# Products of a tile of zeros in TensorE's waits: start of the first attention, ends of stages, one for each head of the second attention

## The chip, the cores and the metric

The kernel runs on the 8 cores of one Trainium2 chip, as one program on each core. Two cores share one batch of four; each works on all 512 tokens of its batch in the first layer and on two tiles of 128 queries in the second. The cores don't exchange data. The time is that of the slowest core, in microseconds (us) of the device. Each core has TensorE (matrix products, written to PSUM), VectorE (DVE), ScalarE (ACT), GpSimd (POOL) and SyncE (SP), which only issues transfers here.

## What is computed

Two decoder layers on x of shape 4 x 512 x 128, each of self-attention, cross-attention and a mixture of experts, every one behind a layernorm without weights and added to x:

```python
x = x + _L0_attn_ref(_layernorm(x), ...)             # 16 heads of 64, l2-normed q and k, 2 null keys, ALiBi, causal
x = x + _L0_xattn_ref(_layernorm(x), ctx_1024, ...)  # 8 heads of 16 over 77 context rows, biases
x = x + _L0_ffn_ref(_layernorm(x), ...)              # 160 experts of 64, top 8 by sigmoid, and a shared one
x = x + _L1_attn_ref(_layernorm(x), ...)             # 16 heads of 8, causal
x = x + _L1_xattn_ref(ctx_1024, ctx_1024, _layernorm(x), mask, ...)  # 16 heads of 8 over 77 context rows
x = x + _L1_ffn_ref(_layernorm(x), ...)              # 8 experts of 256, top 2, clipped swiglu
```

All of it is float32. The tile of zeros that this case is about takes no part in it.

## The kernel before

The program is six stages, one after the other, each a block in which the five engines have their own instruction lists and wait for each other by semaphores. At the end of a block all engines drain and meet in a barrier; then the next stage starts. Every stage starts with a layernorm of x on VectorE, with its square root on GpSimd (`layernorm_vector`, L273, `layernorm_pool`, L298), and its result is transposed by TensorE (the outputs at L774, L1240, L1243, L1505, L1954, L2077).

`keep_busy(k, pe, bank, times)` (L254) issues so many products of `nothing`, a 128x128 bf16 tile of zeros, with itself read four times over (512 columns), into a PSUM bank that nobody needs at that moment. They wait for nothing and nobody waits for them. The kernel before has them at the start of each stage: 18 and 7 in the first attention, 12 in the first cross attention and 8 in the second, 14 and 6 in the first experts, 14 and 2 in the second attention, 9 and 4 in the second experts.

The first attention (`stage_attention_0`, L332) projects q, k and v in split float32 (four tiles of tokens, L790), norms them, transposes q and k of a pair of heads (`prepare_q`, `prepare_k`, L811), multiplies scores (L840), and VectorE adds the bias (L718), ScalarE takes the exponential (L601), GpSimd divides by the sums (L487, `normalize`). TensorE transposes the probabilities of head h in three parts (`transpose_probs`, L849) into a ring of three banks; ScalarE and VectorE copy them out (L609, L732); then values (L870) and the output product (L878). The pairs overlap: scores of pair g+1 go between transposes of pair g. VectorE adds the result to x (L766).

`cross_attention` (L941) serves both cross attentions, with 4 tiles of queries in the first and 2 in the second. Its work comes in four units u of eight heads, each in two halves a: scores (L1178, L1185), maximum and difference on VectorE (L1046, L1047), exponential on ScalarE (L1091), transposes (`transpose_probs`, L1195), copy by ScalarE (L1099), values (L1205), copy (L1106), back to tokens (`to_tokens`, L1215), scaling on VectorE (L1057), `turn` (L1225), copy (L1113) and `project` (L1233), whose output VectorE adds to x (L1065). In the second one (`masked`) ScalarE and GpSimd also prepare the last stage's weights.

The second attention (`stage_attention_1`, L1667) runs over 16 heads: scores of head h+2 (L1907), transposes of head h (L1922), with the maximum on VectorE (L1785), the exponential on ScalarE (L1842) and copies by both (L1849, L1799). Every four heads there is a new q and k product (L1898, L1895) with its preparation on VectorE (L1769, L1776), and values (L1936), which go back to tokens (L1948). The end is a transpose (L1991), a product (L1995) and an add (L1824).

The last stage (`stage_experts_1`, L2000) computes gates, picks the top two by a chain of small VectorE operations (L2194 to L2216), and meanwhile and afterwards multiplies sixteen units of 128 hidden channels.

## Time and profile before

| | us |
|---|---|
| median of 3 runs | 408.24 |
| the runs | 405.31 to 408.75 |
| the profiled execution | 408.83 |
| its span on the slowest core (5) | 407.1 |
| the spans of the 8 cores | 402.3 to 407.1 |

The span goes from a core's first to its last instruction. A row of the timeline gives the start, the duration of a group of like instructions, engine, line, operation, output and inputs, shapes, how many, and in brackets the idle time of the engine before it with what ended it.
### The profile page before, as it was taken

What the parts mean: (1) busy time and instruction counts of PE and PEld (TensorE: products, weight loads), DVE (VectorE), ACT (ScalarE), POOL (GpSimd) and SP (SyncE); (2) the same over time, 40 slices, a digit from 0 to 9 for tenths busy, and PEclk for the clock granted to TensorE, in tenths of its full rate; (3) what the DMA queues carried; (4) which work ended last, traced back from release to release, by engine and by line L of the source; (5) the groups of instructions that cost most, each with busy time, mean ns of one, the idle gap of its engine ahead of it and who ended that gap; (6) DMA issues with size and microseconds to landing.
All of it is one profiled execution on the core that took longest, in us unless ns stands there. A gap on an engine that the chain in (4) does not pass through costs nothing. (4 is left out here: it accounts for less than half of the span.)

```text
span 407.1 us, 6717 instructions; the slowest of 8 cores (402.3 to 407.1 us)
## 1 busy us (share of the span) xinstructions
PE 364.0 (89%) x2146; PEld 247.4 (61%) x2146; DVE 271.3 (67%) x707; ACT 265.5 (65%) x568; POOL 220.7 (54%) x270
## 2 busy tenths in 40 slices
PE   8886799999889888999999999999877797988995
PEld 3665556665674536767777777755355564454795
DVE  3897687788217568598866666683578773735765
ACT  3797777887113727999889889862357674773552
POOL 4401988855207842589998888797220000880433
PEclk9998999999998989999999999999888989998599
DMA  6630000000000031622332331110540000000000
GB/s 144 133 86 2 1 2 0 2 2 0 2 0 2 2 101 46 162 76 60 101 103 65 92 105 37 42 53 0 180 129 2 0 2 0 2 2 0 1 2 13
DMA packets 28498, 17.86 MB, mean 44 GB/s; under 512 B 3560, under 2 KB 27568, under 8 KB 28464
## 3 DMA queue, kind: packets, MB, share of 16 engines
q1 hardware_dynamic: 28464, 17.44, 16.0%
q8 instruction: 17, 0.28, 0.4%
q14 instruction: 17, 0.14, 0.1%
HBM read 17.30 MB, written 0.13 MB: 43 GB/s over the span
## 5 line engine op out<-in xcount | busy, mean ns | idle before, releaser
L1589 ACT ACTIVATE f_act_h<-ps 128x512 f32<-128x512 f32 x80 | 47.3, 600 | 12.7 <-PE ps L251 10.2
L1605 DVE TENSOR_TENSOR f_hid<-f_act_h,ps 128x512 f32<-128x512 f32 x80 | 50.7, 677 | 4.0 <-PE ps L1484 4.0
L1452 POOL TENSOR_TENSOR f_hl<-f_hid,f_hh 128x512 fp32r<-128x512 f32 x39 | 50.9, 1308 | 2.6 <-ACT f_hh L1561 2.6
L1609 DVE TENSOR_TENSOR f_hl<-f_hid,f_hh 128x512 fp32r<-128x512 f32 x34 | 32.9, 967 | 26.8 <-ACT f_hh L1561 26.2
L1561 ACT ACTIVATE f_hh<-f_hid 128x512 fp32r<-128x512 f32 x73 | 46.0, 632 | 6.0 <-DVE f_hid L1605 6.0
L487 POOL TENSOR_SCALAR a_prob<-a_prob,a_rsum 128x130 f32<-128x130 f32 (+3 forms) x64 | 35.8, 576 | 17.0 <-DVE a_rsum L725 17.0
L1444 POOL TENSOR_TENSOR f_gl<-f_raw_g,f_gh 128x512 fp32r<-128x512 f32 x20 | 30.1, 1504 | 17.3 <-ACT f_gh L1545 17.2
L601 ACT ACTIVATE a_prob<-a_sc,a_nmax 128x130 f32<-128x130 f32 (+3 forms) x64 | 35.4, 556 | 6.2 <-DVE a_nmax L718 6.1
L301 POOL TENSOR_TENSOR ln_rstd<-ln_var_eps,mhalf 128x4 f32<-128x4 f32 (+1 forms) x6 | 5.5, 918 | 53.6 <-DVE ln_var_eps L288 51.9
L718 DVE CUSTOM_DVE_ANT_0 a_sc<-ps,a_bias 128x130 f32<-128x130 f32 (+3 forms) x64 | 28.1, 487 | 8.8 <-PE ps L840 5.4
L257 PE MATMUL ps<-nothing 128*128 128x512 bf16 x94 | 30.5, 488 | 3.8 <-PEq L1011 1.4
L249 PE MATMUL ps<-f_hh,f_dh 128*128 128x512 f32 x73 | 32.7, 448 | 0.0
L249 PE MATMUL ps<-f_xh,f_gh 128*128 128x512 f32 x80 | 32.4, 405 | 0.2 <-POOL f_gl L1444 0.2
L1448 POOL TENSOR_TENSOR f_dl<-f_raw_d,f_dh 128x512 fp32r<-128x512 f32 x20 | 27.9, 1397 | 7.1 <-ACT f_dh L1552 7.1
L250 PE MATMUL ps<-f_xh,f_gl 128*128 128x512 f32 x80 | 31.6, 395 | 0.0
L251 PE MATMUL ps<-f_xl,f_gh 128*128 128x512 f32 x80 | 31.6, 394 | 0.0
L732 DVE COPY a_pt<-ps 128x384 f32<-128x384 f32 (+1 forms) x40 | 22.3, 578 | 13.3 <-PE ps L849 13.3
L251 PE MATMUL ps<-f_hl,f_dh 128*128 128x512 f32 x73 | 28.8, 394 | 0.0
L250 PE MATMUL ps<-f_hh,f_dl 128*128 128x512 f32 x73 | 28.6, 391 | 0.0
L849 PE MATMUL ps<-ident,a_prob 128*128 128x128 f32 x160 | 23.0, 281 | 3.8 <-POOL a_prob L487 2.3
L849 PEld LDWEIGHTS ps<-ident,a_prob 128*128 128x128 f32 x160 | 17.2, 141 | 13.2 <-issue 6.3
L840 PE MATMUL ps<-a_kT,a_qT 64*128 64x130 f32 (+4 forms) x160 | 23.2, 413 | 1.3 <-DVE a_nmax L718 1.3
(336 smaller groups left out, 891.9 us busy)
## 6 DMA issues: line engine op xcount, KB each, us to landing
f_raw_g<-in_expert_gates SPq DMA_DIRECT2D x20, 256.0 KB, 3.5
f_raw_d<-in_expert_downs SPq DMA_DIRECT2D x20, 256.0 KB, 3.1
f_dense<-in_dense_pairs SPq DMA_DIRECT2D x4, 768.0 KB, 8.3
a_qn<-in_L_attn_w_q SPq DMA_DIRECT2D x1, 512.0 KB, 6.7
a_kn<-in_L_attn_w_kv SPq DMA_DIRECT2D x1, 512.0 KB, 8.8
a_vv<-in_L_attn_w_kv SPq DMA_DIRECT2D x1, 512.0 KB, 10.1
a_wo<-in_L_attn_w_out SPq DMA_DIRECT2D x1, 512.0 KB, 5.8
x_resid<-in_x SPq DMA_DIRECT2D x1, 256.0 KB, 3.5
```

The source lines that it names most:

```text
L249: pe.matmul(out, lh, rh, start=start, stop=False, skip_group_check=skip)
L250: pe.matmul(out, ll, rh, start=False, stop=False, skip_group_check=skip)
L251: return pe.matmul(out, lh, rl, start=False, stop=stop, skip_group_check=skip)
L257: pe.matmul(k.bank(bank), k.nothing[:], k.nothing[:].unsqueeze(1).to_broadcast([P, 4, P]), start=True, stop=True)
L487: last = pool.tensor_scalar(prob[:, g % 2, e, i, 0:keys(i)], prob[:, g % 2, e, i, 0:keys(i)], rsum[:, g % 2, e, i:i + 1], 0.0, ALU.mult, A ...
L601: act.activation(prob[:, g % 2, e, i, 0:keys(i)], sc[e][i][:], ACT.Exp, scale=-1.0, bias=nmax[:, g % 2, e, i:i + 1], accum_out=sums[:, g % ...
L849: last = pe.transpose(ps[:, bank, at:at + P], prob[:, h // 2 % 2, h % 2, i, NULLS + kt * P:NULLS + (kt + 1) * P], k.ident[:])
L1452: pool.tensor_tensor(hl[w % R][:], hid[w % R][:], hh[w % R][:].bitcast(F32), ALU.subtract).then_inc(s["hl_odd"], 1)
L1561: act.activation(hh[w % R][:], hid[w % R][:], ACT.Copy).then_inc(s["hh_done"], 1)
L1589: act.activation(act_h[w % RA][:], k.bank(HB[w % len(HB)]), ACT.Silu).then_inc(s["act_done"], 1)
L1605: v.tensor_tensor(hid[w % R][:], act_h[w % RA][:], k.bank(CB[w % len(CB)]), ALU.mult).then_inc(s["hid_done"], 1)
L1609: v.tensor_tensor(hl[w % R][:], hid[w % R][:], hh[w % R][:].bitcast(F32), ALU.subtract).then_inc(s["hl_even"], 1)
```

## The change

Products of the tile of zeros are added at these places: in the first attention after the projection (8, once three of the four value tiles are copied), after the transposes of the null keys (6), between the q and k transposes of the first two pairs (2 each), ahead of the first scores (3), and ahead of the probability transposes of heads 0 to 3 (3 each); at the end of both attentions and both cross attentions (4 each); in the waits between the last steps of the cross attentions (2, 3, 3) and of the second attention (3, 3, 2); ahead of the first probability transposes of a cross attention (3), and ahead of each further one in the second cross attention (1 each); and ahead of each head's transposes in the second attention (1 each). At the start of the cross attentions the products fall from 12 to 7 and from 8 to 6. Two waits change their place: in `transpose_probs` of the first attention the wait for the bank now comes ahead of that for the normalized head, and in that of the cross attention the wait for the copied bank ahead of that for the exponential.

```diff
--- before.py
+++ after.py
@@ -790,6 +790,8 @@
                             last = split_product(pe, product(t, j)[:, cols], (xh[:, tok], xl[:, tok]),
                                                  (wqkv[j][0][:, cols], wqkv[j][1][:, cols]))
                         last.then_inc(s["projected"], 1)
+                pe.wait_ge(s["v_free"], NT - 1)
+                keep_busy(k, pe, 0, 8)
                 for taken_out in ("q_free", "k_free", "v_free"):
                     pe.wait_ge(s[taken_out], NT)
                 pe.wait_ge(s["nk_norm"], 3)
@@ -797,6 +799,7 @@
                              k.ident[0:H0 * NULLS, 0:H0 * NULLS])
                 pe.transpose(ps[:, OB, 32:32 + H0 * NULLS], null_raw[:, 1, :, :].rearrange("p e d -> p (e d)"),
                              k.ident[0:H0 * NULLS, 0:H0 * NULLS]).then_inc(s["nT"], 1)
+                keep_busy(k, pe, 0, 6)
 
                 def ring_bank(kind, index):
 
@@ -841,9 +844,11 @@
                     last.then_inc(s["score"], 1)
 
                 def transpose_probs(h, n):
+                    bank, at = ring_bank("abc"[n], h), 0
                     if n == 0:
+                        if h < 4:
+                            keep_busy(k, pe, bank, 3)
                         pe.wait_ge(s["normalized"], h + 1)
-                    bank, at = ring_bank("abc"[n], h), 0
                     for kt in GROUPS[n]:
                         for i in range(kt, NT):
                             last = pe.transpose(ps[:, bank, at:at + P], prob[:, h // 2 % 2, h % 2, i, NULLS + kt * P:NULLS + (kt + 1) * P],
@@ -881,7 +886,9 @@
 
                 for g in range(2):
                     prepare_q(g)
+                    keep_busy(k, pe, 0, 2)
                     prepare_k(g)
+                keep_busy(k, pe, 0, 3)
                 pe.wait_ge(s["nk_out"], 1)
                 for n in range(3):
                     score(0, n)
@@ -935,6 +942,7 @@
                 for t in range(NT):
                     pe.matmul(ps[:, YB, t * P:(t + 1) * P], pn[:, t * P:(t + 1) * P], nw[:], start=False, stop=False, skip_group_check=True)
                 project(PAIRS - 1).then_inc(s["y_tok"], 1)
+                keep_busy(k, pe, 2, 4)
     k.n_ln += 1
 
 
@@ -1188,9 +1196,10 @@
 
                 def transpose_probs(u, a):
                     n = 2 * u + a
-                    pe.wait_ge(s["exp_done"], n + 1)
                     if n >= 2:
                         pe.wait_ge(s["pt_evac"], n - 1)
+                    keep_busy(k, pe, T[a], 3 if n == 0 else 1 if masked else 0)
+                    pe.wait_ge(s["exp_done"], n + 1)
                     for j in range(4):
                         last = pe.transpose(ps[0:KC, T[a], j * P:(j + 1) * P], pr[u][:, 4 * a + j, :], k.ident[:])
                     last.then_inc(s["ptr"], 1)
@@ -1235,7 +1244,7 @@
                 def query(g):
                     pe.matmul(query_slot(g), c.wt[:, 0, :], of_tiles(zT, g), start=True, stop=True).then_inc(s["q_done"], 1)
 
-                keep_busy(k, pe, 0, 12 if tiles == NT else 8)
+                keep_busy(k, pe, 0, 7 if tiles == NT else 6)
                 pe.wait_ge(s["z_first"], 1)
                 pe.transpose(ps[:, Z[0], 0:P], k.z[:, 0, :], k.ident[:]).then_inc(s["zTr"], 1)
                 pe.wait_ge(k.z_ready, k.n_ln + 1)
@@ -1280,10 +1289,14 @@
                 values(3)
                 if tiles == U:
                     turn(2)
+                keep_busy(k, pe, T[0], 2)
                 to_tokens(3)
                 project(tiles - 2)
+                keep_busy(k, pe, T[0], 3)
                 turn(tiles - 1)
+                keep_busy(k, pe, T[0], 3)
                 project(tiles - 1)
+                keep_busy(k, pe, T[0], 4)
     k.n_ln += 1
 
 
@@ -1915,6 +1928,7 @@
                     if n == 0 and h >= 2:
                         pe.wait_ge(s["pt_a"], h - 1)
                     if n == 0:
+                        keep_busy(k, pe, PB + h % 2, 1)
                         pe.wait_ge(s["exp_done"], h * NQ + NQ)
                     at = 0
                     for kt in range(SHARED_KT, KEYS[1] // P) if n else range(SHARED_KT):
@@ -1985,15 +1999,19 @@
                     if h % 4 == 1 and h > 1:
                         values(h // 4 - 1)
                 values(G - 1)
+                keep_busy(k, pe, PB, 3)
                 to_tokens(G - 1)
+                keep_busy(k, pe, PB, 3)
                 pe.wait_ge(s["o_scaled"], G)
                 for t in range(NQ):
                     last = pe.transpose(ps[:, SB, t * P:(t + 1) * P], osc[:, t, :, :].rearrange("p h e -> p (h e)"), k.ident[:])
                 last.then_inc(s["oscTr"], 1)
+                keep_busy(k, pe, PB, 2)
                 pe.wait_ge(s["osc_out"], 1)
                 for t in range(NQ):
                     last = pe.matmul(ps[:, SB + 1, t * P:(t + 1) * P], oscT[:, t * P:(t + 1) * P], k.wo1[:], start=True, stop=True)
                 last.then_inc(s["y_done"], 1)
+                keep_busy(k, pe, PB, 4)
     k.n_ln += 1
```

## Rows read from the trace of the kernel before

**Rows 1.** The page: busy tenths of TensorE and its granted clock in 40 slices.
```profile
PE   8886799999889888999999999999877797988995
...
PEclk9998999999998989999999999999888989998599
```

**Rows 2.** Clock and span of the cores, best and worst of the eight.
```profile
core 2: 402.3 us, clock 0.969
...
core 5: 407.1 us, clock 0.951
```

**Rows 3.** Stages of core 5: us, busy by engine, clock, DMA share, GB/s.
```profile
121.63:145.42 23.79, 20.53 (x160) 12.22 (x161) 14.90 (x53) 11.64 (x31) 17.31 (x29) 0.93 0.01 1
...
288.44:345.97 57.53, 45.65 (x317) 29.97 (x317) 39.48 (x132) 34.59 (x66) 4.88 (x10) 0.88 0.18 56
345.97:367.22 21.25, 17.62 (x152) 10.30 (x153) 11.41 (x39) 14.64 (x35) 16.66 (x15) 1.00 0.01 2
367.22:407.10 39.88, 34.12 (x197) 26.92 (x197) 25.36 (x80) 17.14 (x45) 12.35 (x17) 0.80 0.01 4
```

**Rows 4.** The same, core 0: both cross attentions and the second attention.
```profile
122.82:145.71 22.89, 18.84 (x160) 11.52 (x161) 14.78 (x52) 11.57 (x31) 17.33 (x29) 1.00 0.01 1
287.96:342.18 54.22, 40.09 (x317) 26.45 (x317) 39.20 (x132) 33.73 (x66) 4.89 (x10) 0.99 0.21 59
342.18:365.93 23.75, 20.12 (x153) 11.39 (x154) 11.41 (x40) 14.57 (x35) 16.69 (x15) 0.86 0.01 2
```

**Rows 5.** The same, core 2: last stage.
```profile
366.30:402.25 35.95, 30.08 (x197) 23.62 (x197) 27.24 (x80) 17.00 (x45) 12.75 (x17) 0.94 0.02 5
```

**Rows 6.** The same, core 5: the long low stretch of the last stage.
```profile
377.80:388.00 10.20, 10.20 (x42) 8.22 (x40) 6.43 (x16) 5.62 (x16) 4.32 (x6) 0.50 0.01 2
```

**Rows 7.** Products of zeros: core 5's (min/median/max ns), timelines core 5, 0.
```profile
L257 PE MATMUL ps<-nothing x94: 376/380/634, 1.2 to 371.7; 128*128 128x512 bf16 x94
...
346.44 1.89 PE L257 MATMUL ps<-nothing 128*128 128x512 bf16 x8
...
343.08 2.34 PE L257 MATMUL ps<-nothing 128*128 128x512 bf16 x5
```

**Rows 8.** Timeline of TensorE, core 5, first attention.
```profile
36.74 1.69 PE L840 MATMUL ps<-a_kT,a_qT 64*128 64x130 f32 x16
...
46.03 0.98 PE L849 MATMUL ps<-ident,a_prob 128*128 128x128 f32 x7
...
50.38 0.55 PE L849 MATMUL ps<-ident,a_prob 128*128 128x128 f32 x3 [0.99 <-DVE a_pt L732]
...
53.34 0.98 PE L849 MATMUL ps<-ident,a_prob 128*128 128x128 f32 x7 [0.79 <-POOL a_prob L487]
```

**Rows 9.** Timeline of VectorE, core 5: its first copy of head 0's probabilities.
```profile
47.05 0.56 DVE L732 COPY a_pt<-ps 128x384 f32<-128x384 f32 x1 [2.13 <-PE ps L849]
```

**Rows 10.** Timeline of VectorE, core 5: end of the first attention.
```profile
120.56 0.69 DVE L766 TENSOR_TENSOR x_resid<-x_resid,ps 128x512 f32<-128x512 f32 x1 [7.79 <-PE ps L878]
```

**Rows 11.** Timeline, core 5: first probability transposes of the first cross attention.
```profile
131.46 1.10 PE L1195 MATMUL ps<-ident,x_pr 128*77 128x128 f32 x8
...
132.16 0.59 ACT L1099 ACTIVATE x_pT<-ps 77x512 f32<-77x512 f32 x1 [0.98 <-PE ps L1195]
```

**Rows 12.** Timeline, core 5: end of the second cross attention.
```profile
366.01 0.49 PE L1233 MATMUL ps<-x_wo,x_oT 128*128 128x128 f32 x2 [0.37 <-ACT x_oT L1113]
366.54 0.29 DVE L1065 TENSOR_TENSOR x_query<-x_query,ps 128x128 f32<-128x128 f32 x1 [1.09 <-PE ps L1233]
367.22 0.49 DVE L279 BATCH_NORM_STATS2 ln_stats<-x_query 128x6 f32<-128x128 f32 x2 [0.39 <-PEq L1011]
```

**Rows 13.** Timeline of VectorE, core 0, second attention.
```profile
319.49 0.69 DVE L1785 CUSTOM_DVE_ANT_0 a_sc<-ps,a_mask 128x512 f32<-128x512 f32 x1 [0.24 <-PE ps L1907]
```

**Rows 14.** Timeline, core 5: start of the last stage.
```profile
369.03 0.60 DVE L291 TENSOR_SCALAR ln_out<-x_query,ln_mean_var,ln_rstd 128x128 f32<-128x128 f32 x2 [0.83 <-POOL ln_rstd L301]
...
370.74 0.49 PE L2077 MATMUL ps<-ident,ln_out 128*128 128x128 f32 x2
```

## The prediction

> **What bounds the kernel now.** I read the views from coarse to fine. First the page's clock row: TensorE's granted clock is whole in most of the run and falls in a slice near the tenth part, in two near the third part, in several between 0.7 and 0.85 of the span and near the end [rows 1]. Then the clock and span of each core: of eight cores doing the same program the best took 402.3 us at a mean clock of 0.969, the worst 407.1 us at 0.951 [rows 2]. So the cores differ by the clock, and the time is that of the unluckiest. Then I cut the slowest core at the first TensorE instruction of each stage and read busy time and clock of each stage [rows 3], and set the same stages of other cores beside it. There lies what the change can win. The first cross attention took 23.79 us at clock 0.93 on core 5 and 22.89 us at 1.00 on core 0 [rows 3, 4]: 0.9 us. The second attention took 57.53 us at 0.88 against 54.22 us at 0.99: 3.3 us. The second cross attention took 21.25 us on core 5 at 1.00 and 23.75 us on core 0 at 0.86: 2.5 us that core 5 doesn't lose. The last stage took 39.88 us at 0.80 against 35.95 us at 0.94 on core 2 [rows 3, 5]: 3.9 us, nearly all in one stretch of 10.2 us at a clock of 0.50 (1.2 GHz) in which TensorE is busy without a gap [rows 6].
>
> These differences have to be held against what the added products cost. A stage here is a chain in which TensorE, ScalarE and VectorE hand each other short pieces: TensorE is busy 45.65 of the second attention's 57.53 us and 17.62 of the second cross attention's 21.25. A product that runs in a wait costs nothing; one that runs where TensorE goes straight on delays everybody behind it.
>
> **Price of one product.** Eight of them took 1.89 us on core 5 at the whole clock; the last one's tail of 0.38 us taken off, one starts every (1.89 - 0.38) / 7 = 0.215 us. Five took 2.34 us on core 0 at the low clock: (2.34 - 0.63) / 4 = 0.43 us each [rows 7]. (380 and 634 ns are the middle and the longest of the 94.)
>
> **The first attention.** Between the last projection and the first scores 8 + 6 + 2 + 2 + 3 products are added. The 8 and the 6 fit into waits (the last value copy, then the norms). The last 3 stand ahead of the scores at 36.74, which follow the key transposes without a wait [rows 8]: 3 x 0.215 = 0.65 us, less what the transposes before them gain if they no longer run at the low clock. Bounds 0 and 0.65; I take 0.3. Then 3 products stand ahead of the probability transposes of heads 0 to 3. Head 0's transposes start at 46.03 right behind the scores, with no idle time in front [rows 8], and VectorE has been waiting 2.13 us for them [rows 9]: 0.65 us in full. Head 1's products come ahead of two waits for emptied banks, the second of 0.99 us at 50.38 [rows 8], which swallow them: 0. Head 2's transposes wait 0.79 us at 53.34 for GpSimd's normalization [rows 8]: 0. Head 3's follow other transposes straight on, as head 0's did, and from 60 us TensorE has no gap left: 0.65. Bounds 0 and 4 x 0.65 = 2.6; taken 1.3. The 4 products at the very end run beside VectorE's add of 0.69 us [rows 10], 4 x 0.215 = 0.86: 0.15. Moving the bank wait ahead of the wait for the normalized head, and the new wait for the third value copy, cost nothing: what is queued behind them needs later events of the same engines. Sum +1.75. No DMA is moved or added.
>
> **The first cross attention.** With the clock whole at its start it gains the 0.9 us above. Its first products fall from 12 to 7, which gains nothing more, since the layernorm ends later than they do at the whole clock. The 3 ahead of the first probability transposes stand between scores and transposes that run without a gap, and ScalarE sits idle 0.98 us for them [rows 11]: +0.65. Later additions (2, 3 and 3) fit into waits but for about 0.1. The 4 at the end are the dear ones. The stage ends with an add of 0.29 us on VectorE, begun 0.04 us after the last product, and 0.39 us after it the next stage starts [rows 12] (read in the other cross attention, which runs the same code). TensorE's last product ends at 366.50, VectorE's add at 366.83: 0.33 us of cover for 0.86 us: +0.55. Sum -0.9 + 0.65 + 0.1 + 0.55 = +0.4.
>
> **First experts.** Nothing is changed inside; 0. Its start is at the low clock too, but the layernorm sets its beginning.
>
> **The second attention.** Four low stretches cost core 5 3.3 us. Two of them come before the first of the per-head products, so I count half as saved: -1.65 (bounds 0 and 3.3). The sixteen single products cost between 0 and 16 x 0.215 = 3.4 us. In the clean stage on core 0 the busiest engine is TensorE with 40.09 of 54.22 us, VectorE has 39.20 [rows 4]; so no engine is full. Where VectorE waits for the scores that come right behind a head's transposes, as the 0.24 us at 319.49 [rows 13], a product ahead is paid; I count that for five of the sixteen heads, 5 x 0.215. I take 1.0. The end (3, 3, 2 products) fits into waits; the last 4 meet an add whose length lies between the two shown, estimated +0.35. Sum -0.3.
>
> **The second cross attention.** Core 5 ran it at the whole clock, so nothing is won there. The 3 ahead of unit 0's transposes cost 0.65 as before; the seven single ones between 0 and 7 x 0.215 = 1.5, taken 0.5 (ScalarE, which also prepares weights here, is busy 14.64 of 21.25 us [rows 3], and its copies wait for the transposes); waits at the end 0.1; the last 4 +0.55. Sum +1.8. A core like core 0 pays the same 1.8 and gets 2.5 back.
>
> **The last stage.** Its 9 first products run at the low clock and hold up the first transposes: the layernorm is done at 369.03 + 0.60 = 369.63, they start at 370.74 [rows 14]. Warm from the stage before, 9 x 0.215 us are over long before: -1.1. The long low stretch from 377.8 follows the routing arithmetic, where the change puts nothing: 0 (bounds 0 and -3.9).
>
> **Sum on core 5:** 1.75 + 0.4 + 0 - 0.3 + 1.8 - 1.1 = +2.55, so 407.1 becomes 409.65 us. The profiled execution itself took 408.83 us, 1.7 more than its span and 0.6 above the median of 408.24. Put on the median: 408.24 + 2.55 = **410.8 us**.
>
> By a rule of the Trainium skill ("TensorE: Matmul & The Clock Gate", Part 1) the ramp penalty is under 1% of a typical kernel's span. By that sentence the change could win at most 4 us. The rows say that low clock costs core 5 0.9 + 3.3 + 3.9 + 1.1 = 9.2 us, 2.3% [rows 3 to 5, 14], so the trace disagrees; but only 3.65 us of it lie where the change adds products.
>
> **Rivals.** (1) *Nothing is hidden.* The single products ahead of each head all lie on the chain through TensorE, ScalarE and VectorE: second attention +2.4 more, second cross attention +1.0, head 1 of the first attention +0.65: 414.9 us. For it: in the second half of the second attention the three engines follow each other closely. Against: TensorE idles 14 of 54 us there [rows 4]. It decides from the third quarter of the 3.4 us on. Chance 0.2. (2) *The products are mostly hidden and the slowest core loses its late stretch.* The five groups that I charged in mid stage (1.3 + 0.65 + 1.0 + 0.65 + 0.5 = 4.1 us) shrink to 1, and the clock in the last stage holds through the routing on every core, as it did on core 2 [rows 5]: -3.1 - 3.9 gives 403.8 us. Against: nothing is added at that place, and one core of eight is enough to set the time. Chance 0.2. (3) *Only the late stretch goes*, since a stage that begins earlier relative to the clock's changes meets them elsewhere: 406.9 us, chance 0.1. (4) *The change doesn't do what it says*: the clock falls at the stage starts all the same and the products then cost 0.43 us each. The gains of 0.9 + 1.65 + 1.1 = 3.65 us are gone, and two of the four ends cost 0.86 more each: about 416 us, chance 0.05; the products of rows 7 brought the clock back wherever they ran on, which speaks against it. The forecast keeps 0.45.
>
> **Numbers.** About 1% is what a measurement of this kernel can tell from no change: 404.2 and 412.3 us. Faster: 0.16 of (2) and 0.01 of (3) = 0.17. Slower: 0.17 of (1), 0.04 of (4) and 0.08 of the forecast's spread = 0.29. Same: 0.54. The forecast's own range is 408 to 413.5. The range of 404 to 415 takes in (1), (3) and the edge of (2).
>
> **What would show it.** The clock by stage: the first cross attention and both later ones near 1.00, its start without the low stretch; the last stage's first transposes about 2.5 us after its start instead of 3.5. Stage lengths on a clean core: first cross attention 24.1, second attention 55.6 with no low stretch, second cross attention 23.0. TensorE instead of VectorE last at the ends of four stages. A last stage of about 39 us on the slowest core and 35 on others. I am wrong if the second attention or a cross attention on a clean core is no longer than before (products hidden), or if the last stage's long stretch is gone on all cores.

## The result and the profile after

The changed kernel takes 410.25 us (median of 18 runs) beside 408.23 us for the kernel before: ratio 1.0049, 95% interval 1.0037 to 1.0062. By the 1% of the prediction that is no change, 0.55 us under the forecast of 410.8; the small difference is a real one, on the slower side. In three of these 18 runs (and in one of the kernel before) the cores of one die ran slower, as happens with any kernel; the ratios, and the medians of the experiments below, leave such runs out (here that gives 410.09 and 408.21 us). Each experiment is given as a ratio to the kernel before, run beside it on the same chip.

The profiled execution took 410.09 us. Its clock and span of each core, against [rows 2]:

```profile
core 0: 403.6 us, clock 0.996
...
core 4: 408.4 us, clock 0.977
```

The change does what it says: the mean granted clock of the eight cores was between 0.951 and 0.970 and is now between 0.977 and 0.996. The time did not fall. Busy time and clock by stage of the slowest core, against [rows 3] (columns: stretch, length, busy and count of TensorE, of its weight loads, VectorE, ScalarE, GpSimd, clock, DMA share, GB/s):

```profile
0.00:122.75 122.75, 115.12 (x745) 75.09 (x745) 81.16 (x249) 78.08 (x189) 59.78 (x118) 1.00 0.17 31
122.75:146.93 24.18, 20.64 (x171) 12.23 (x172) 14.84 (x53) 11.60 (x31) 17.34 (x29) 1.00 0.00 1
146.93:289.93 143.00, 136.44 (x614) 94.97 (x615) 99.01 (x158) 109.17 (x204) 110.01 (x81) 1.00 0.29 74
289.93:346.51 56.58, 47.62 (x344) 30.48 (x345) 39.42 (x131) 34.18 (x66) 4.89 (x10) 0.94 0.21 57
346.51:369.62 23.11, 21.30 (x172) 12.10 (x173) 11.50 (x39) 14.72 (x35) 16.66 (x15) 1.00 0.00 1
369.62:408.38 38.76, 32.61 (x197) 26.17 (x197) 25.35 (x80) 17.10 (x45) 12.40 (x17) 0.84 0.02 4
```

and of core 0, which has no low stretch at all before its last microseconds, against [rows 4]:

```profile
122.81:146.99 24.18, 20.64 (x170) 12.24 (x171) 14.84 (x53) 11.58 (x31) 17.29 (x29) 1.00 0.00 1
290.01:345.25 55.24, 44.82 (x344) 28.90 (x345) 39.41 (x131) 33.93 (x66) 4.89 (x10) 1.00 0.19 58
345.25:368.36 23.11, 21.31 (x173) 12.11 (x173) 11.49 (x40) 14.72 (x35) 16.64 (x15) 1.00 0.00 1
368.36:403.59 35.23, 28.83 (x197) 22.90 (x197) 27.23 (x80) 16.97 (x45) 12.74 (x17) 0.96 0.02 5
```

Slowest core against slowest core, stage by stage. The pair of profiles differs by 1.3 us, the medians by 2.0, so that one profile is a rough guide to the sum:

| stage | before, core 5 | after, core 4 | measured | predicted |
|---|---|---|---|---|
| first attention | 121.63 | 122.75 | +1.12 | +1.75 |
| first cross attention | 23.79 | 24.18 | +0.39 | +0.4 |
| first experts | 143.02 | 143.00 | 0 | 0 |
| second attention | 57.53 | 56.58 | -0.95 | -0.3 |
| second cross attention | 21.25 | 23.11 | +1.86 | +1.8 |
| last stage | 39.88 | 38.76 | -1.12 | -1.1 |
| span | 407.1 | 408.4 | +1.3 | +2.55 |

The late low stretch is still there on cores 2, 3, 4 and 7 (here core 4's, against [rows 6]), and TensorE waits three times just ahead of it. At the stage's start the transposes now come 2.46 us after it (369.62 to 372.08), not 3.5:

```profile
379.20:389.40 10.20, 10.20 (x41) 8.05 (x39) 6.59 (x17) 5.49 (x16) 4.34 (x6) 0.50 0.00 1
...
372.08 0.44 PE L2095 MATMUL ps<-ident,ln_out 128*128 128x128 f32 x2 [0.36 <-DVE ln_out L291]
...
376.10 0.39 PE L249 MATMUL ps<-f_xh,f_wh 128*128 128x256 f32 x1 [0.21 <-DVE f_gate L2196]
377.44 0.38 PE L249 MATMUL ps<-f_xh,f_wh 128*128 128x256 f32 x1 [0.72 <-ACT f_val L2172]
378.44 0.28 PE L2119 MATMUL ps<-ident_bf,f_parts 128*24 128x128 bf16 x2 [0.38 <-DVE f_parts L2234]
```

The end of the second cross attention, against [rows 12]: the add starts at 368.38 and ends at 368.67, the four products run on to 369.20, 0.53 us longer, and the next stage starts 0.42 us behind them. TensorE is now last.

```profile
367.95 0.39 PE L1242 MATMUL ps<-x_wo,x_oT 128*128 128x128 f32 x2
368.17 1.03 PE L257 MATMUL ps<-nothing 128*128 128x512 bf16 x4
368.38 0.29 DVE L1073 TENSOR_TENSOR x_query<-x_query,ps 128x128 f32<-128x128 f32 x1 [1.12 <-PE ps L1242]
369.62 2.10 PE L257 MATMUL ps<-nothing 128*128 128x512 bf16 x9 [0.42 <-PEq L1019]
```

The first attention, core 5 after against core 5 before [rows 8] (TensorE; the first two rows are those of before, its first q transposes and its first values). The three products ahead of the scores and the three ahead of head 0's transposes lie between instructions that otherwise run without a gap:

```profile
32.84 0.97 PE L811 MATMUL ps<-ident,a_qn 128*128 128x128 f32 x4 [1.54 <-DVE a_qn L441]
...
57.53 1.73 PE L870 MATMUL ps<-a_pt,a_vv 128*64 128x512 f32 x8
...
32.24 0.66 PE L814 MATMUL ps<-ident,a_qn 128*128 128x128 f32 x4
...
35.40 0.60 PE L814 MATMUL ps<-ident,a_kn 128*128 128x128 f32 x4
35.84 0.81 PE L257 MATMUL ps<-nothing 128*128 128x512 bf16 x3
36.58 1.69 PE L843 MATMUL ps<-a_kT,a_qT 64*128 64x130 f32 x16
...
45.86 0.82 PE L257 MATMUL ps<-nothing 128*128 128x512 bf16 x3
46.52 0.93 PE L854 MATMUL ps<-ident,a_prob 128*128 128x128 f32 x7
...
58.62 1.73 PE L875 MATMUL ps<-a_pt,a_vv 128*64 128x512 f32 x8
```

Cut at these rows: from the first q transposes (32.84 before, 32.24 after) to the scores 3.90 before and 4.34 after, +0.44; on to head 0's transposes 9.29 and 9.94, +0.65; on to the first values (57.53 before) 11.50 and 12.10, +0.60, which is head 3; from there to the end of the stage 64.10 and 64.53, +0.43. That is +2.12.

One thing is new. In the first experts a core with the whole clock ends its 14 products 3.2 us after the stage's start, and TensorE then waits for the layernorm. On core 5 the last step of that layernorm, four operations of VectorE, takes 1.12 us; on cores 0 and 1 it takes 2.1 us, beside a subtraction of GpSimd that runs at the same time. The long step itself is not new: core 5 of before had it too (2.07 us), but its 14 products ran 4.87 us, at the low clock at first, and left a wait of only 0.53 us. In order: core 5 of before, then core 5, core 0 and core 1 of after.

```profile
148.70 2.07 DVE L291 TENSOR_SCALAR ln_out<-x_resid,ln_mean_var,ln_rstd 128x128 f32<-128x128 f32 x4 [1.14 <-POOL ln_rstd L301]
150.82 0.66 PE L1505 MATMUL ps<-ident,ln_out 128*128 128x128 f32 x4 [0.53 <-DVE ln_out L291]
...
150.71 1.12 DVE L291 TENSOR_SCALAR ln_out<-x_resid,ln_mean_var,ln_rstd 128x128 f32<-128x128 f32 x4 [1.14 <-POOL ln_rstd L301]
151.88 0.66 PE L1518 MATMUL ps<-ident,ln_out 128*128 128x128 f32 x4 [1.27 <-DVE ln_out L291]
152.39 1.27 POOL L1457 TENSOR_TENSOR f_gl<-f_raw_g,f_gh 128x512 fp32r<-128x512 f32 x1 [1.72 <-ACT f_gh L1558]
...
150.27 2.10 DVE L291 TENSOR_SCALAR ln_out<-x_resid,ln_mean_var,ln_rstd 128x128 f32<-128x128 f32 x4 [1.14 <-POOL ln_rstd L301]
151.02 1.26 POOL L1457 TENSOR_TENSOR f_gl<-f_raw_g,f_gh 128x512 fp32r<-128x512 f32 x1 [0.79 <-ACT f_gh L1558]
152.42 0.66 PE L1518 MATMUL ps<-ident,ln_out 128*128 128x128 f32 x4 [2.25 <-DVE ln_out L291]
...
152.20 0.90 PE L1518 MATMUL ps<-ident,ln_out 128*128 128x128 f32 x4 [2.22 <-DVE ln_out L291]
152.90 2.77 PE L257 MATMUL ps<-nothing 128*128 128x512 bf16 x6
```

The stage takes 142.03 us on core 5, 143.02 on core 0, and 144.24 on core 1, where behind the wait of 2.22 us the clock falls and the next six products take 2.77 instead of 1.46 us. Cores 1, 2 and 7 have this stretch; cores 0, 4 and 6 have not, though core 0 waits as long (2.25 us). A wait of this length lets the clock fall on some cores and not on others.

### The profile page after: what moved, and what is told of

The parts are those of the page before. It is cut to its first block and busy times, and to the rows that moved or that the text cites. A ratio compares the mean times of both kernels' runs of the same rounds, so it can differ in the third digit from the quotient of the medians.

```text
span 408.4 us, 6883 instructions; the slowest of 8 cores (403.0 to 408.4 us)
## 1 busy us (share of the span) xinstructions
PE 373.7 (92%) x2241; PEld 251.0 (61%) x2241; DVE 271.3 (66%) x707; ACT 264.9 (65%) x568; POOL 221.1 (54%) x270
## 5 line engine op out<-in xcount | busy, mean ns | idle before, releaser
L257 PE MATMUL ps<-nothing 128*128 128x512 bf16 x189 | 55.2, 411 | 3.2 <-DVE nothing L646 1.2
L257 PEld LDWEIGHTS ps<-nothing 128*128 128x128 bf16 x189 | 18.8, 104 | 25.7 <-issue 14.0
```

The costliest lines, as they stand in the source:

```text
L257: pe.matmul(k.bank(bank), k.nothing[:], k.nothing[:].unsqueeze(1).to_broadcast([P, 4, P]), start=True, stop=True)
```

## The experiments

Theory A: each term of the sum is what the prediction says, the low clock is what is left on the slowest core, and the two can be separated: paid products taken out, unfilled waits filled. The rivals: the paid products are what holds the clock, or the middle of the stages hides them. All lengths of stages are from one profile each; on cores at the whole clock they agree within 0.1 us, but for the first experts with their two lengths of the layernorm. The length of the first attention is read from the q transposes on where it matters, since the arrival of the weights ahead of them differs between runs.

### No products at the end of four stages

The same line goes in the first and the second attention and in `cross_attention`, which both cross attentions run:

```diff
                 project(tiles - 1)
-                keep_busy(k, pe, T[0], 4)
```

> The changed kernel without the four products of zeros at the very end of the first attention, both cross attentions and the second attention; everything else stays. Theory (the last barrier arrival is TensorE's, and the products beyond the cover of the last add are paid): on a core whose clock is whole the first attention 122.9 -> 122.75, first cross attention 24.18 -> 23.65, second attention 55.24 -> 54.85, second cross attention 23.11 -> 22.6, so the slowest core 1.6 us less and the time about 408.6 us, VectorE last at each of the four ends again. Rival (these products bridge the layernorm, and without them the clock falls at the start of the next stage): low stretches of 3.4 us appear at 123, 147, 345 or 368 us, and each gives back 0.5 to 1.1 us in the stage that follows, so that the time stays at 409.5 to 411.

407.94 us, ratio 0.9972 (0.9942 to 1.0001). Core 0:

```profile
123.74:147.36 23.62, 19.77 (x166) 11.92 (x167) 14.85 (x53) 11.59 (x31) 17.30 (x29) 1.00 0.00 1
292.00:346.80 54.80, 43.97 (x340) 28.56 (x341) 39.41 (x131) 33.93 (x66) 4.88 (x10) 1.00 0.19 59
346.80:369.35 22.55, 20.45 (x168) 11.78 (x169) 11.50 (x39) 14.72 (x35) 16.65 (x15) 1.00 0.00 1
```

The ends cost 24.18 - 23.62 = 0.56, 55.24 - 54.80 = 0.44 and 23.11 - 22.55 = 0.56 us: the three terms of 0.55, 0.35 and 0.55. At the end of the first attention the next stage starts 0.38 us after the add again, and not 0.56: 0.18 us (0.15). The rival's stretches at 123 us did come on three cores (1, 3 and 7), and the first cross attention took 23.62 us there too: the clock was low while TensorE had little but products of zeros to do ahead of the layernorm, and gave nothing back. By the ratios the kernel is 3.1 us faster than the changed one, and the four ends account for 1.7 of it; the late stretch was on one core here instead of four, which may be part of the rest.

### No single products ahead of the heads

```diff
                     if n == 0:
-                        keep_busy(k, pe, PB + h % 2, 1)
                         pe.wait_ge(s["exp_done"], h * NQ + NQ)
...
-                    keep_busy(k, pe, T[a], 3 if n == 0 else 1 if masked else 0)
+                    keep_busy(k, pe, T[a], 3 if n == 0 else 0)
```

> The changed kernel without the single product ahead of each head in the second attention and without the seven single ones in the second cross attention. Theory (five of sixteen and about two of seven lie on the chain): second attention on a core at the whole clock 55.24 -> about 54.5 (between 54.2 and 54.9), second cross attention 23.11 -> 22.6, time about 409.0 us if no clock falls. Rival 1, all of them paid: 55.24 -> 51.8 and 23.11 -> 21.6. Rival 2, all hidden in waits: both stages unchanged within 0.1 us. Rival 3, they hold the clock: low stretches of 3.4 us come back between 300 and 345 us and the second attention is as long as before (56.7 us) or longer on those cores.

410.29 us, ratio 1.0023 (0.9985 to 1.0061). Core 1 (second attention, second cross attention), then core 2:

```profile
289.95:344.60 54.65, 42.40 (x328) 27.42 (x328) 39.20 (x131) 33.79 (x66) 4.88 (x10) 1.00 0.20 59
344.60:367.14 22.54, 20.16 (x165) 11.30 (x165) 11.51 (x39) 14.68 (x35) 16.66 (x15) 1.00 0.00 1
...
292.03:348.36 56.33, 46.30 (x328) 30.28 (x329) 39.57 (x131) 34.46 (x66) 4.89 (x10) 0.91 0.17 57
```

At the whole clock the sixteen products cost 55.24 - 54.65 = 0.59 us (the worth of 2.7 of them, not 5) and the seven 0.57. Neither all paid nor all hidden. But the third rival is also true in part. Five of eight cores show low stretches in the second attention here (three in the changed kernel), and on four of the five the stage takes 56.2 to 56.3 us. Those near 290 and 302 us also come where the single products are in place. Those near 326 us, on three cores here, don't: in the eight kernels of this case that have the single products (64 cores) no low stretch begins between 305 and 345 us. So they hold the clock there. Whether they give back all they cost can't be told from the time: 1.0023 against 1.0049, with intervals that overlap.

### Heads 1 and 2 alone, nothing ahead of the cross attentions' first transposes

```diff
                     if n == 0:
-                        if h < 4:
+                        if h in (1, 2):
                             keep_busy(k, pe, bank, 3)
...
-                    keep_busy(k, pe, T[a], 3 if n == 0 else 1 if masked else 0)
+                    keep_busy(k, pe, T[a], 1 if masked and n else 0)
```

> The changed kernel with the three products ahead of a head's probability transposes in the first attention kept for heads 1 and 2 alone (heads 0 and 3 lose theirs), and without the three ahead of the first transposes of both cross attentions. Theory (heads 0 and 3 pay 0.65 us each, heads 1 and 2 pay nothing, the cross attentions 0.65 each, all at the whole clock): first attention 122.9 -> 121.6, first cross attention 24.18 -> 23.5, second cross attention 23.11 -> 22.45; time about 407.7 us. Rival (they are hidden or made up for later in the stage, since VectorE and ScalarE set the middle of it): the three stages stay within 0.2 us of the changed kernel.

407.82 us, ratio 0.9974 (0.9948 to 1.0001). The first attention as a whole did not come down to the 121.6 us expected (122.1 to 125.1), since its projection ends about 1 us later here than in the changed kernel; so it is read piece by piece. The first cross attention took 23.61 us (-0.57), the second 22.50 (-0.61), 0.65 expected of each. In the first attention the stretch from the scores to head 0's transposes is 9.28 us on core 2, as before (9.29); from there to the transposes at 53.51 us, behind the products of heads 1 and 2, it is 46.19 to 53.51 = 7.32, as before 46.03 to 53.34 = 7.31: heads 1 and 2 pay nothing. And from head 0's transposes to the first values it is 57.70 - 46.19 = 11.51, as before: head 3's 0.6 is gone too. The rival falls.

### The last stage's waits filled, with ten products and with six

```diff
                     if w == SPREAD:
+                        keep_busy(k, pe, YB, 4)
                     hidden(w)
                     if w == SPREAD:
+                        keep_busy(k, pe, YB, 6)
                         combine_parts()
```

> The changed kernel with four more products of zeros ahead of the last hidden product before the routing results are taken and six ahead of the products that spread them, in the last stage (and in it alone). Theory (the late low stretch near 378 us follows a TensorE wait for the routing arithmetic, and filling that wait keeps the clock): no core has a low stretch after 376 us, the last stage takes 35.2 to 35.8 us on all eight cores, the slowest core is near 405.5 us of span and the time 406.8 us. Rival 1 (the stretch comes from somewhere else): four of eight cores still have it, 37.3 and 38.8 us. Rival 2 (the ten products lie on the chain): all cores take 35.2 + 2.1 = 37.3 us or more and nothing is won on the slowest beyond 1.5 us.

409.57 us, ratio 1.0021 (0.9996 to 1.0045). Then sized to the three waits of the profile after (0.21, 0.72, 0.38 us):

```diff
+                        if w == SPREAD:
+                            keep_busy(k, pe, YB, 1)
                         pe.wait_ge(s["g_out"], w - 1)
...
+                        if w == SPREAD:
+                            keep_busy(k, pe, YB, 3)
                         pe.wait_ge(s["v_out"], w - 1)
...
                     if w == SPREAD:
+                        keep_busy(k, pe, YB, 2)
                         combine_parts()
```

> The changed kernel with six more products of zeros in the last stage, sized to its three waits there (0.21, 0.72 and 0.38 us of idle TensorE): one ahead of the last gate product before the routing results, three ahead of its value product, two ahead of the products that spread the routing. Theory (the late low stretch follows from these waits; ten products held the clock but 1.1 us of them lay on the chain): last stage 35.2 to 35.4 us on all eight cores, no low stretch after 376 us. Rival (only the surplus products, which shift everything by 1.1 us, kept the clock): low stretches of 6.8 or 10.2 us near 378 us on some cores, last stage 37.3 or 38.8 us there.

408.53 us, ratio 0.9988 (0.9969 to 1.0007). Ten products on core 3, then six on core 0:

```profile
371.22:407.55 36.33, 30.95 (x207) 23.88 (x207) 27.66 (x80) 16.86 (x45) 12.58 (x17) 0.98 0.02 5
...
371.34:406.59 35.25, 30.10 (x203) 23.33 (x203) 27.26 (x80) 17.00 (x45) 12.77 (x17) 0.98 0.02 5
```

In both kernels all eight cores lie within 0.05 us of these lengths and none has a late stretch. Ten hold the clock and cost 1.1 us on every core; six, in the waits, hold it and cost nothing. The ten products therefore won less in their stage than expected (36.3, not 35.2 to 35.8), and the time of 409.57 us missed the 406.8 by more than that: the rest lies in stages that this experiment does not touch. That the late stretch follows TensorE's waits for the routing is shown by the six, which fill these waits and nothing else.

### The new wait in the first experts: two repairs apart

First the cause, GpSimd's subtraction:

```diff
                 layernorm_pool(k, pool)
+                pool.wait_ge(k.z_ready, k.n_ln + 1)
                 gate_low(0)
```

> The changed kernel with one wait more: in the first expert stage GpSimd starts its first subtraction of gate weights (1.27 us) only once the stage's layernorm is finished. Theory (in the profile of the changed kernel one of VectorE's four last layernorm operations takes 1.3 instead of 0.34 us on the cores where this subtraction runs beside it; that makes the stage 143.0 instead of 142.05 us, and with the low clock that follows TensorE's wait of 2.2 us 144.2): all four operations take 0.34 us, the stage takes 142.05 us on all eight cores and no core has a low stretch near 153 us; slowest core 1 to 2 us less, about 409 us. Rival (the three lengths 142.05, 143.0 and 144.2 come from the transfers of the weights, which the subtraction only follows): the stage still has lengths a full us apart on different cores.

Then the wait itself:

```diff
-                keep_busy(k, pe, HB[2], 14)
+                keep_busy(k, pe, HB[2], 20)
                 pe.wait_ge(k.z_ready, k.n_ln + 1)
```

> The changed kernel with 20 instead of 14 products of zeros at the start of the first expert stage. Theory (at the whole clock 14 of them end after 3.0 us, TensorE then waits 1.3 or 2.2 us for the layernorm, and the clock falls behind the 2.2 us on some cores): 20 of them end after 4.3 us, ahead of the layernorm at 4.45 or 5.43 us, cost nothing, and no core has a low stretch near 153 us; the stage takes 142.05 or 143.0 us, never 144.2. Rival (the low stretch near 153 us comes from something else): some of the cores still show it, with 144.2 us.

Each did what was expected in its stage. With GpSimd's wait the four operations take 343, 344 and 346 ns (shortest, middle, longest), and the stage 142.14 to 142.17 us on all eight cores; with 20 products one operation still takes 1305 ns, the stage takes 142.06 to 142.08 or 143.00 to 143.05 us, never 144.2, and in neither has a core a low stretch near 153 us. The rows: the layernorm step of core 2 and the first cross attention and first experts of core 3 with GpSimd's wait, then the layernorm step and the 20 products of core 2 in the other kernel:

```profile
L291 DVE TENSOR_SCALAR ln_out<-x_resid,ln_mean_var,ln_rstd x4: 343/344/346, 151.2 to 152.0; 128x128 f32<-128x128 f32 x4
...
123.88:150.32 26.44, 23.48 (x170) 13.71 (x171) 15.16 (x52) 11.43 (x31) 17.29 (x29) 0.87 0.00 1
150.33:292.50 142.17, 136.45 (x615) 94.97 (x615) 99.03 (x158) 109.18 (x204) 110.05 (x81) 1.00 0.26 75
...
L291 DVE TENSOR_SCALAR ln_out<-x_resid,ln_mean_var,ln_rstd x4: 335/344/1305, 151.6 to 153.3; 128x128 f32<-128x128 f32 x4
148.31 4.48 PE L257 MATMUL ps<-nothing 128*128 128x512 bf16 x20 [0.42 <-PEq L1019]
```

Yet neither kernel got faster: 412.28 us (ratio 1.0070, 1.0039 to 1.0101; five runs) and 411.16 us (1.0058, 1.0037 to 1.0079; four runs). I had expected about 409 of the first. Against the changed kernel (1.0049, 1.0037 to 1.0062) neither is clearly slower. The slowest core of either profile has the late stretch, with a last stage of 38.8 us, but so has that of the changed kernel. What it has more is elsewhere: with GpSimd's wait, core 3 took 26.44 us for the first cross attention, with a low stretch of 6.8 us from 129.1 us on, and with either repair the first attention is over 1.1 to 1.4 us later. The edits touch neither stage. The late stretch itself is on three of eight cores with GpSimd's wait and on six with 20 products, against four in the changed kernel.

### Both the wait of GpSimd and the six late products

> The changed kernel with two repairs at once: GpSimd's wait in the first expert stage, and the one, three and two products in the last stage. Each alone gave 412.3 and 408.5 us. Theory (the wait alone lost only because more cores then met the late low stretch, which the products in the last stage take away): first experts 142.15 us and last stage 35.2 us on all eight cores, no low stretch near 153 or 378 us, slowest core about 405 us and the time about 407 us. Rival (the wait itself costs time somewhere else): 408.5 us or more, with another stage longer.

407.76 us, ratio 0.9985 (0.9959 to 1.0010). All eight cores: first experts 142.14 to 142.18, last stage 35.22 to 35.28 us, no stretch near 153 or 378 us; the slowest core 405.0. From the kernel with GpSimd's wait alone this one differs by the six late products, and by the ratios they are worth 0.85%, 3.5 us. From the kernel with the six alone (0.9988) it differs by GpSimd's wait, which saves 0.9 or 2.1 us of the first experts on six of eight cores; the two ratios are 0.03% apart, and their intervals too wide to say what becomes of that in the time. The time is 0.8 us above my 407. Most of the cores' difference is now the second attention, 55.2 us on five of them and 56.1 to 56.8 on three.

### The change without its paid products

Besides the ends, the single products, heads 0 and 3 and the threes of the cross attentions, the three ahead of the first scores go:

```diff
-                keep_busy(k, pe, 0, 3)
                 pe.wait_ge(s["nk_out"], 1)
```

> The changed kernel with nothing added, only without the products that were paid (the four at the end of four stages, the single ones ahead of the heads of the second attention and of the second cross attention, the three ahead of both cross attentions' first transposes, of heads 0 and 3 of the first attention and of its first scores). Removed cost by the measured terms: first attention 0.65 + 0.65 + 0.65 + 0.1, first cross attention 0.56 + 0.57, second attention 0.44 + 0.6, second cross attention 0.57 + 0.6 + 0.61, together 6.0 us. Theory (the terms add up, the low stretches near 153, 291 to 302 and 378 us stay on some cores): first cross attention 23.05, second attention 54.2 to 55.6, second cross attention 21.35, last stage 35.2 to 38.8 us, slowest core about 402.5, time 404 to 405 us, ratio 0.990. Rival (the removed products held the clock, so that more cores fall into the low stretches): 406 us or more, ratio 0.995 or above.

405.96 us, ratio 0.9920 (0.9886 to 0.9955), between the two expectations: by the ratio nearer to the theory's 0.990, by the time at the rival's 406. The profiled run, with 402.89 us, is one of the fastest. On a core with the whole clock in these three stages the terms add up: first cross attention 23.06, second cross attention 21.35, second attention 54.19 us (core 4). But the second attention of core 2 has four low stretches again, as core 5 of before [rows 3]:

```profile
287.13:344.67 57.54, 47.12 (x325) 30.57 (x324) 39.47 (x132) 34.45 (x66) 4.89 (x10) 0.88 0.16 56
```

By the ratios (1.0049 - 0.9920 = 1.3%, 5.3 us) most of the removed 6.0 us was gained; by the medians (410.09 and 405.96) 4.1 us. The removed products had held the clock to some degree: seven of eight cores have low stretches in the second attention here, three in the changed kernel. How much that costs, the interval leaves open. The two waits that the change put in another order are still so here, and the first scores come 3.69 us after the first q transposes, not 4.34: the three products ahead of them cost their 0.65 us in full.

### Paid products out, waits filled

To the kernel just shown are added GpSimd's wait, 20 products at the start of the first experts, the six late ones, and eight ahead of the first scores of the second attention, where TensorE waited 2.01 us:

```diff
                 last.then_inc(s["v_done"], 1)
+                keep_busy(k, pe, SB, 8)
                 for h in range(AHEAD):
```

> The change without the products that were paid and with others where TensorE waits. Out: the four at the end of four stages, the single ones ahead of each head of the second attention and of the second cross attention, the three ahead of both cross attentions' first transposes, of heads 0 and 3 of the first attention and of its first scores. In: 20 instead of 14 at the start of the first experts, the wait of GpSimd there for the layernorm, eight ahead of the first scores of the second attention (a wait of 2.0 us), and one, three and two in the last stage. Theory (the terms add up, and the clock holds in the second attention as its wait of 2.0 us is filled): first attention 121.5 to 122.5, first cross attention 23.05, first experts 142.05, second attention 54.2, second cross attention 21.3, last stage 35.2 us, together about 398 us of span and 400 us, a ratio of 0.98. Rival (with fewer products the clock falls at the stage starts and in mid stage again): 3.4 us stretches cost 0.7 to 2 us in two or three stages per core, 403 to 406 us, a ratio near 0.99.

402.45 us, ratio 0.9843 (0.9823 to 0.9863). The expectation was 400, with the rival 403 to 406; it came out 0.55 us below the rival and 2.45 above the theory. One of the best cores shows the sum, the slowest what is missing (core 2's first cross and second attention, then core 0's):

```profile
121.68:144.74 23.06, 20.74 (x164) 12.32 (x164) 14.79 (x53) 11.62 (x31) 17.33 (x29) 0.93 0.00 1
286.90:341.08 54.18, 43.27 (x333) 27.83 (x333) 39.20 (x132) 33.72 (x66) 4.89 (x10) 1.00 0.20 59
...
122.31:146.50 24.19, 20.48 (x164) 12.44 (x164) 14.98 (x53) 11.45 (x31) 17.34 (x29) 0.93 0.00 1
288.67:343.82 55.15, 44.62 (x333) 28.68 (x333) 39.38 (x132) 34.18 (x66) 4.89 (x10) 0.97 0.19 58
```

Both cross attentions stand at a clock of 0.93, and one takes 1.13 us more: core 2's low stretch begins with the stage (121.7 us), under products of zeros, core 0's in its middle (127.7 us), under the scores. Then the remaining waits of the second attention:

```diff
                     if with_queries(h):
+                        if with_queries(h) == 3:
+                            pe.wait_ge(s["pt_a"], h - 1)
+                            keep_busy(k, pe, PB + h % 2, 5)
                         prepare(with_queries(h), 0)
...
                     if with_keys(h):
+                        pe.wait_ge(s["pt_a"], h)
+                        keep_busy(k, pe, PB + (h + 1) % 2, 4 if with_keys(h) == 1 else 2)
                         prepare(with_keys(h), 1)
```

> The lean and filled kernel (ratio 0.984) with three more groups of products of zeros in waits of the second attention: four, two and two ahead of the key products of the groups 1, 2 and 3 (TensorE waits 1.22, 0.58 and 0.57 us there), five ahead of the last query products (1.37 us). Theory (the low stretches of 3.4 us at 312 to 323 us on five or six of eight cores, 1.0 us each, follow these waits): second attention 54.2 us on all cores, slowest core 1 us less, about 401.5 us. Rival (they lie on the chain or the clock falls elsewhere): second attention 54.5 to 55.5 us, no gain or up to 0.5 us lost.

400.61 us, ratio 0.9809 (0.9779 to 0.9839), 2.4% less than the changed kernel. The second attention takes 54.18 to 54.22 us on all eight cores, with thirteen products more and nothing paid; the cores lie between 397.2 and 398.8 us. Low stretches are left: core 7, the slowest, has one in the middle of its first cross attention (24.18 us), and cores 2 and 3 have one in the first experts, near 164 us, that no other profile shows.

### The same additions without the change

> The kernel before, without any product of the change, with only what the lean and filled kernel had added: 20 products at the start of the first experts, GpSimd's wait there, eight products ahead of the first scores of the second attention, one, three and two in the last stage. Theory (the change's products at starts and ends keep the clock at the stage starts, worth 0.9 us in the first cross attention, up to 2.5 in the second and 1.1 in the last stage on the cores that need them): first attention 121 to 123, first cross attention 22.9 to 23.8, first experts 142.2, second attention 54.2 to 56, second cross attention 21.3 to 23.8, last stage 35.9 to 37.1 us; slowest core about 402, time 404 to 405 us, 0.5% above the lean and filled kernel. Rival (the change's products are worth nothing, all that helps are the additions): 402.5 us or less, the same as the lean and filled kernel.

409.29 us, ratio 1.0004 (0.9984 to 1.0025). The rival falls, and my figure of 404 to 405 as well. The additions give nothing on the kernel before and 0.8% on the change without its paid products (0.9920 to 0.9843): they pay only where the clock is already held. The clock is back at 0.949 to 0.964, with five to eight low stretches a core between 30 and 372 us. Five cores take 23.7 us for the second cross attention, and the 20 products, which now start at the low clock, run past the layernorm: they take 6.16 us, not 4.48, and the first experts 143.4 to 144.4 us. Core 0:

```profile
145.72 6.16 PE L257 MATMUL ps<-nothing 128*128 128x512 bf16 x20 [0.72 <-PEq L1011]
151.72 0.60 PE L1506 MATMUL ps<-ident,ln_out 128*128 128x128 f32 x4
```

## Why the prediction was right, and where it was not

**Right.** The time, the mechanism and most of the list of what is paid. The time agrees better than its terms: the first attention cost 0.37 us more than forecast and the second attention 0.65 us less, which partly cancels, and in the profiles the slowest core of after was ahead by 0.99 us before any added product ran (both below). At the whole clock, measured by leaving products out (predicted in brackets): ends of the cross attentions 0.56 and 0.56 us (0.55 each), of the second attention 0.44 (0.35); three products ahead of the cross attentions' transposes 0.57 and 0.61 (0.65 each); seven single ones 0.57 (0.5); heads 0 and 3 of the first attention 0.65 and 0.60 (0.65 each), heads 1 and 2 nothing (0). Clean stages came out at 24.18, 55.24 and 23.11 us (24.1, 55.6, 23.0), the last one at 35.2 on four cores and at most 38.8 (35 and 39), and its transposes 2.46 us after the start (2.5).

**Second attention, mis-sized.** "I count that for five of the sixteen heads": the singles cost 0.59 us, not 1.0. One wait of VectorE for scores was shown and its share of the heads guessed. On the other side the change halved the low stretches, as written, but saved more: two stretches cost 56.58 - 55.24 = 1.34 us where four had cost 3.3, so 1.97 instead of 1.65. Both misses go the same way, and make -0.95 out of -0.3.

**First attention, terms too small.** "Bounds 0 and 0.65; I take 0.3" was 0.44: the three products cost 0.65, and the whole clock under the transposes gave back 0.21. "Moving the bank wait ahead of the wait for the normalized head ... cost nothing": from the first values to the last add it is 63.02 us on core 5 of before and 63.26 of after, 0.24 us more, and 63.26 to 63.28 in the kernel without the paid products too. Behind the first values only this order of two waits is left of the change there, but it was not tried alone. With the 0.2 us of the end (TensorE last, 0.15 predicted) that makes up the last 0.43. Local sum 2.12 instead of 1.75. That the slowest core shows only +1.12 is no merit of the change: the last product of its projection began at 27.85 us instead of 28.84, before any added product. That part of the agreement in the sum is chance.

**First experts, a step that failed.** "Nothing is changed inside; 0." On core 4 that is what stands there, 143.00 against 143.02. But three other cores pay 1.2 us: starting warm, the stage's old 14 products are over sooner, TensorE waits 2.2 us, and on these three the clock falls. A stage in which nothing is edited changes when its predecessor hands over another clock. The runs with 20 products, and with GpSimd's wait, show that the wait is needed for it, as each removes the stretch; why the clock holds on other cores with the same wait stays open.

**The late stretch** was put at 0 on the slowest core, with -3.9 as a rival for all cores. It went from some cores and came to others: without late products it was on 4 of 8 cores in the changed kernel, and on 1, 0, 2, 3, 6 and 0 cores in six others; with them on none of 48. What was argued, that nothing is added where it arises, was right, and filling that place is worth up to 3.5 us on a core. What decides which cores have it, with the same waits on all, stays open.

**The size of the whole.** The best kernel here is 1.9% faster than before, at a clock of 0.985 to 0.995 instead of 0.951 to 0.970. At most 0.9 us of its 7.8 us are those of GpSimd's wait (first experts 142.15 instead of 143.0 us). By the rule of the Trainium skill ("TensorE: Matmul & The Clock Gate", Part 1), that the ramp penalty is under 1% of a typical kernel's span, there would be less to win; the runs show more, in a kernel that has waits in every stage.

## What to carry over

Products of zeros are worth their place, not their number: one that stands in a wait of TensorE costs nothing, one between instructions that follow each other costs its 0.215 us on every core, and four ahead of a barrier outlast the last add. Some of those that cost time also hold the clock, so that taking them out is only safe once the waits are filled. Read each wait of TensorE in the trace, put in as many as fit, and no more; then look again, because a warmer stage has longer waits of its own. And judge a repair of the clock by the time and by all cores and stages: one that is right in its own stage can leave the time as it was, while a low stretch elsewhere sets it.

## What was not expected of the hardware

A layernorm operation of VectorE, with one tile and two columns of scalars as inputs, took 1305 ns instead of 344 when GpSimd's subtraction of two SBUF tiles (1.26 us) ran beside it, and with the two kept apart all four took 343 to 346 ns. This agrees with the Trainium skill ("SBUF — State Buffer", Who interferes with whom), by which such an operation, where it can run in a two-port mode, and GpSimd exclude each other for a whole instruction; in which mode it ran, no row here shows.

What a low clock costs goes by what runs under it. Two first cross attentions at 0.93 took 23.06 and 24.19 us: in the first the stretch lay mostly under products of zeros ahead of the layernorm and cost nothing against the clean stages of the same kernel (23.06 to 23.07 us), in the other it lay under the scores.
